# An early table load, unread matmuls in the first wait, and two pieces of set-up made later, in an eight-core kernel of attention, experts, a resampler and a ternary feed-forward layer

## The diff under test

- ScalarE does an unread Exp of a constant tile right after it has issued its DMAs, so its function table is loaded there.
- TensorE does seven unread matmuls (128x128 weights, 512 columns, bfloat16) as soon as the bfloat16 identity is made, and two more after the turn of tile 0 and of tile 1. They write a bank that nothing has been put in yet.
- GpSimd makes the routing constants only after VectorE has written the first `z`. In step 2 it does the power for tile 2 ahead of `k_wide` of tile 0, where it did it behind.
- VectorE makes the bias rows at the end of step 2, behind `z` of tile 2, where it made them at the start of step 2.

```diff
--- before.py
+++ after.py
@@ setup
+    first_exp = m.sb("first_exp", [P, 16])
...
+    def scalar_first(act):
+
+        act.wait_ge(filled, 1)
+        act.activation(first_exp[:], half_pow[:], ACT.Exp)
+
+    def warm_tensor(pe, bank, count):
+
+        for _ in range(count):
+            pe.matmul(bank[:].rearrange("p (r n) -> p r n", r=4), ident_b[:],
+                      ident_b[:].rearrange("p (o n) -> p o n", o=1).broadcast_to([P, 4, P]), start=True, stop=True)
+
@@ causal_attention, vector
         for s in range(NT + LAGS):
-            if s == 2:
-
-                dve.wait_ge(bv_turned, 1)
-                dve.tensor_tensor(b_out[:], ps_out[0:1, 0:D], bo[:], ALU.add).then_inc(b_out_done, 1)
-                three_rows(dve, b_out[:], b_rest[:], b_rows, b_out_done, 1)
             if live(s, 0):
...
                 dve.tensor_scalar(z[:, b, :], xres[:, t, :], mean_var[:, b, 0:1], rstd[:, b, :],
                                   ALU.subtract, ALU.mult).then_inc(z_done, 1)
+            if s == 2:
+
+                dve.wait_ge(bv_turned, 1)
+                dve.tensor_tensor(b_out[:], ps_out[0:1, 0:D], bo[:], ALU.add).then_inc(b_out_done, 1)
+                three_rows(dve, b_out[:], b_rest[:], b_rows, b_out_done, 1)
@@ causal_attention, gpsimd
         for s in range(NT + LAGS):
+            if s == 2:
+                t, b = s, s % 2
+                pool.wait_ge(norm_steps, 3 * (t + 1))
+                pool.tensor_tensor(rstd[:, b, :], var_eps[:, b, :], c.half_pow[:, 0:1], ALU.pow).then_inc(rstd_done, 1)
             if live(s, 2):
...
-            if live(s, 0):
+            if live(s, 0) and s != 2:
                 t, b = s, s % 2
                 pool.wait_ge(norm_steps, 3 * (t + 1))
                 pool.tensor_tensor(rstd[:, b, :], var_eps[:, b, :], c.half_pow[:, 0:1], ALU.pow).then_inc(rstd_done, 1)
...
             if s == 0:
+                pool.wait_ge(z_done, 1)
                 c.routing_constants(pool)
@@ causal_attention, tensor
     def tensor(pe):
+        pe.wait_ge(c.picked, 2)
+        c.warm_tensor(pe, ps_pT[0], 7)
         c.basic_ready(pe)
...
                 pe.transpose(ps_T[:, P:2 * P], ctx_rows[:, t, :], c.ident[:]).then_inc(xc_turned, 1)
+                if t < 2:
+                    c.warm_tensor(pe, ps_pT[0], 2)
@@ build, scalar
             c.load(act)
             attn.loads(act)
+            c.scalar_first(act)
             attn.scalar(act)
```

More of the change, by code:

```diff
@@ L198, in setup @@
     stage.count_tensor, stage.count_vector = count_tensor, count_vector
+    stage.scalar_first, stage.warm_tensor, stage.picked = scalar_first, warm_tensor, picked
     return stage
```

## The program it belongs to

```python
x = x + tanh(g_xattn[0]) * attention0(layernorm(x), ctx, ctx)      # 16 heads of width 8, causal, 64 rows
x = x + tanh(g_ffn[0])   * experts(layernorm(x))                    # 8 experts of width 512, best 2 of each row
x = x + tanh(g_xattn[1]) * perceiver(ctx, layernorm(x), mask)       # 16 heads of width 64, keys from ctx and x
x = x + tanh(g_ffn[1])   * ternary_ffn(x)                           # quantized rows and weights, width 512
```

## Where the time went without the edit

| what | value |
|---|---|
| time, median of 3 runs | 391.82 us (391.0 to 410.69) |
| the profiled execution: its time, the span on its slowest core | 394.45 us, 392.7 us (core 0) |
| spans of the eight cores | 384.9 to 392.7 us |
| granted TensorE clock of the cores, mean over the span | 0.903 (core 0) to 0.922 |
| busy share: PE, DVE, ACT, POOL | 82%, 71%, 63%, 50% |

### Profiler output for the unedited kernel

The page is one execution under the profiler, slowest core; times in us unless marked ns, Lnnn a source line. Parts: engine busy times, 40 slices in busy tenths (PEclk is TensorE's granted clock), DMA queues, the critical chain, the costliest instruction groups (busy, mean ns, idle before and its releaser), DMA issues. The chain is left out here.

```text
span 392.7 us, 9571 instructions; the slowest of 8 cores (384.9 to 392.7 us)
## 1 busy us (share of the span) xinstructions
PE 323.5 (82%) x3357; PEld 231.7 (59%) x3357; DVE 280.8 (71%) x698; ACT 247.3 (63%) x660; POOL 194.6 (50%) x231
## 2 busy tenths in 40 slices
PE   0779888611999999877789999999999999997652
PEld 0446556501577777434567677776877777666521
DVE  2587768787497777335657878889899988966463
ACT  0568767515566665033869896979989898874232
POOL 4478767323533320148655666857676464602120
PEclk9999899555899999998969999999999999998655
DMA  4613313382122391100000000000000000000000
GB/s 124 211 53 102 102 52 102 100 213 91 47 49 55 56 41 36 28 20 13 3 13 3 2 16 2 15 4 15 2 16 8 3 8 3 8 2 9 1 7 21
DMA packets 12228, 16.22 MB, mean 41 GB/s; under 512 B 1955, under 2 KB 9254, under 8 KB 12182
## 3 DMA queue, kind: packets, MB, share of 16 engines
q1 hardware_dynamic: 9718, 12.53, 11.1%
q0 software_dynamic: 1248, 2.56, 5.0%
q10 hardware_dynamic: 1216, 0.53, 0.5%
HBM read 13.05 MB, written 2.56 MB: 40 GB/s over the span
## 5 line engine op out<-in xcount | busy, mean ns | idle before, releaser
L1077 POOL TENSOR_TENSOR perceiver_rnorm<-perceiver_square_sums,half_pow 128x8 f32<-128x8 f32 x48 | 79.2, 1658 | 30.8 <-DVE perceiver_square_sums L1216 30.4
L1108 ACT ACTIVATE probs<-bank,perceiver_neg_peak 128x128 f32<-128x128 f32 x128 | 45.2, 368 | 3.1 <-DVE perceiver_neg_peak L1152 2.5
L1226 PE MATMUL bank<-w_h,perceiver_z_h 128*128 128x256 bf16 (+1 forms) x144 | 41.9, 291 | 1.7 <-DVE oT L1160 1.3
L1216 DVE TENSOR_REDUCE perceiver_square_sums<-perceiver_squares 128x8 f32<-128x512 f32 x48 | 31.5, 681 | 16.6 <-ACT perceiver_squares L1134 16.4
L1227 PE MATMUL bank<-w_l,perceiver_z_h 128*128 128x256 bf16 (+1 forms) x144 | 41.8, 290 | 0.0
L1228 PE MATMUL bank<-w_h,perceiver_z_l 128*128 128x256 bf16 (+1 forms) x144 | 41.7, 289 | 0.0
L836 POOL DMA_INDIRECT experts_rows_blk<-z_out,row_of x23 | 22.2, 964 | 36.6 <-PE bank L866 25.4
L1200 DVE SCALAR_TENSOR_TENSOR perceiver_qk_n<-perceiver_rnorm,bank 128x512 f32<-128x512 f32 x48 | 31.9, 682 | 7.5 <-POOL perceiver_rnorm L1077 7.4
L1134 ACT ACTIVATE perceiver_squares<-bank 128x512 f32<-128x512 f32 x48 | 27.7, 618 | 3.5 <-PE bank L1228 3.2
L1059 POOL DMA_INDIRECT perceiver_expert_y<-sorted_y,slot x16 | 15.9, 991 | 25.4 <-DMA sorted_y<-experts_rows_blk 21.7
L1108 ACT ACTIVATION_READ_ACCUMULATOR probs<-bank,perceiver_neg_peak 128x1 f32 x128 | 26.5, 207 | 0.0
(11 more groups left out here) (258 smaller groups left out, 914.9 us busy)
## 6 DMA issues: line engine op xcount, KB each, us to landing
attention_raw<-split_w SPq DMA_DIRECT2D x16, 480.0 KB, 3.5
sorted_y<-experts_rows_blk SPq DMA_DIRECT2D x23, 64.0 KB
ternary_raw<-tern_w SPq DMA_DIRECT2D x1, 768.0 KB, 5.9
z_out<-z_rows SPq DMA_DIRECT2D x8, 64.0 KB, 3.0
perceiver_w_out<-perc_out SPq DMA_DIRECT2D x1, 512.0 KB
out<-xres SPq DMA_DIRECT2D x8, 64.0 KB, 1.5
experts_rows_blk<-z_out,row_of POOLq DMA_INDIRECT x23
ctx_rows<-ctx ACTq DMA_DIRECT2D x1, 320.0 KB, 9.0
```

The lines of the kernel that those rows point to most:

```text
L1077: pool.tensor_tensor(rnorm[:, b], square_sums[:, b], c.half_pow[:, 0:8], ALU.pow).then_inc(rnorm_done, 1)
L1108: act.activation(probs[:, b, u], scores[:, u // 2, u % 2, :], ACT.Exp, bias=neg_peak[:, b, u:u + 1], accum_out=sums[:, b, u:u + 1]).then_i ...
L1216: dve.reduce_sum(square_sums[:, b], squares[:, b].rearrange("p (h d) -> p h d", d=D1), AX.X).then_inc(reduced, 1)
L1226: pe.matmul(out, s_h, w_h[:, cols], start=True, stop=False)
```

## Timing with the edit

Run time went up by 1.1%.

The changed kernel takes 396.16 us (median of 10 runs, 393.91 to 397.18) where the kernel before takes 391.74 us: a ratio of 1.0114, 95% interval 1.0086 to 1.0141. It is slower by 1.1%, some 4.4 us. The profiled execution took 396.85 us, its slowest core (core 5) 395.1 us; the cores' spans are 384.6 to 395.1 us, the granted clocks 0.886 to 0.926. In the two profiled executions the mean span of the eight cores went from 386.9 to 391.4 us. Executions in which the cores of one half of the chip run slower at a lower granted clock are left out of the ratios and of the means over all executions.

A forecast was written before the change was run, and what follows sets the result against it. Filling the first pipeline, up to VectorE's first row maxima (20.25 us before), was to count: 1.2 us gained (maxima near 19.0), less one held cast, taken as about 0.3 us gain, giving 391.5 us, range 387.0 to 395.5.

The forecast's parts named there:

- way to the other side: Start-up: both casts held, maxima near 22.5 us, TensorE idle and slow again, kernel at 394.5 us.
- the early table load: Tile 0: the table load (1.28 us) leaves the way between the turn and ScalarE's copy; little of it counts.
- the shorter first z: Tile 0: z, 0.97 us beside GpSimd's memsets, gets some 0.6 us shorter; little of it counts.
- tiles 1 and 2 waiting for their rows: Start-up: tiles 1 and 2 wait for rows of x until 11.45 us, so little of tile 0's 1.9 us counts.
- one cast is held, the faster scores pay for it: At 14 to 20 us: one bias cast held, costing up to 1.9 us, offset by faster scores; gain about 0.3 us.
- middle case: Between no cast held and two held: one is held, and the kernel gains about 0.3 us.
- The faster scores: First scores, with TensorE at its higher speed: about 1.1 us where they took 1.78.
- One for one: From the first row maxima on: a shift of the start reaches the kernel's end about one for one.

## Review

### Why the prediction was wrong

**The main cause.** The bias rows (a row of 128 numbers that TensorE needs before it makes the first scores) were moved behind the norm of tile 2, to where GpSimd's spreading of k for tile 1 (k_wide) and its first weight subtraction run, and the unread matmuls brought the first of these two forward. On core 5, the slowest, a cast and a subtraction of one row took 1.88 and 1.99 us, where they take 0.21 and 0.28 us alone; TensorE waited 5.35 us for them and was at 1.2 GHz behind that wait (granted clock 0.50), and the first row maxima moved from 9.6 to 12.1 us behind the landing of the input rows of tiles 1 and 2, as the mean of the cores. It is shown three ways: with the bias rows first again the changed kernel took 391.1 us instead of 396.2; with their late place kept but GpSimd's instruction held back until they were done, 393.1 us; and without the unread matmuls, when only one operation was held, 393.0 us.

**What was right.** The way to the other side was described: bias operations held beside k_wide of tile 1 and the weight subtraction, with TensorE idle and slow again. The norm z of tile 2 came earlier and was still held (1.91 us), and it ended 4.9 us behind the landing where about 5 was forecast. And the early table load and the shorter first z gained little: with only these, the later constants and the earlier power kept, the kernel took 393.4 us, a ratio of 1.0004. The reason that was given, tiles 1 and 2 waiting for their rows, is only part of it: on a core whose rows landed at the same time as before, the product for the bias rows started 1.9 us earlier, and this let the bias rows, left in their old place, run unheld ahead of GpSimd's instruction. The prediction did not see that, and so not that their move had become needless.

**The step that failed: "one cast is held, the faster scores pay for it".** The prediction took this middle case, with a gain of 0.3 us, and set the case of two held operations aside as the way to the other side, at 394.5 us. Three things are wrong in it.

- The number held. Two operations were held on six of the eight cores of the profiled execution. On the other two, cores 0 and 3, TensorE was at the lower level when it projected tile 1 (1.06 us for the last four matmuls, 0.61 at the higher level), and it was one. The number hangs on when k_wide of tile 1 starts, and that hangs on TensorE's speed, which the same change raised. The prediction used the higher speed for the gain in the scores but not for the earlier start of the instruction that does the holding.
- The sum. The faster scores were already in the start of the maxima without a held cast (19.0 us), so they could not pay a second time. One held cast of up to 1.9 us gives up to 20.9 us by the prediction's own numbers, some 0.6 us later than the 20.25 us before, and not 0.3 us earlier.
- The price of one held operation. Without the unread matmuls one was held on all eight cores, and the first maxima stood 11.1 us behind the landing. Where none was held and TensorE was at its higher level (four cores of the kernel with GpSimd held back) it was 8.0 us. That is 3.1 us for one: 1.7 us are the held operation, and nearly all the rest is TensorE, which made the two mask matmuls and the scores in 1.01 and 1.99 us instead of 0.59 and 1.09. The kernel was 0.3% slower than before. For two held the prediction had the maxima at 22.5 us, which is 11.05 us behind the landing on its core; they stood 12.5 to 12.8 us behind it on the six cores.

Two smaller terms were short as well: the five bias operations, none held, take 1.4 us and not 1.1, and from their end to the maxima it is 1.8 us at TensorE's higher level and 3.2 at the lower, where the sum had 1.4.

**The faster scores did not come.** They were forecast at 1.1 us and took 1.99 us on seven of the eight cores and 1.68 on the eighth. The unread matmuls did not keep TensorE at its higher level up to there. On core 5 the first seven had ended by 5.6 us, two more ran from 9.26 us, and the projection of tile 0 at 11.26 us still ran at the lower level (1.06 us for its last four matmuls); that of tile 1 ran at the higher level, and behind the wait of 5.35 us TensorE was at the lower one again. A short wait is no safe side either: with GpSimd held back, TensorE waited 2.3 us on each of four cores, and the scores took 1.09 us on two of them, 1.81 and 1.99 us on the others.

**The baseline was an outlier.** The maxima at 20.25 us, which the sum started from, are those of the one core whose rows landed 2.6 to 3.4 us later than on the others; on the other seven they start at 17.8 to 18.2 us. As the mean of the cores the shift is 3.0 us (18.3 to 21.3), of which 0.45 us is a later landing in that execution.

**"One for one" was right for the cores' mean, and too little for the slowest.** Taken over all executions, the mean span of the cores changes by about 1.0 us for each us by which the first maxima move behind the landing (a straight line through the seven kernels, with one profiled execution each for the maxima): for the changed kernel 3.0 us more span for 2.5 us of shift. The time is that of the slowest core, and it grew by 4.4 us. Where the other 1.4 us come from was not settled; the kernel before alone differed by 0.4 us between the two sessions compared. The kernel with GpSimd held back shows the same from the other side: its maxima come 1 us earlier than before and its mean span is 1.1 us shorter, but its time is not (393.1 us, ratio 0.9985 to 1.0057).

**The range.** 387.0 to 395.5 us ended 0.7 us below the result, 396.2 us. Its upper end left 1.0 us above the time for two held casts, 394.5 us, and that case came true on most cores with the maxima later than it had them.

### What to carry to other kernels

Before a small operation is moved to a "free" place in one engine's order, look at what the neighbouring engine runs at that place, and at whether the rest of the change moves that neighbour too. Here the late bias rows cost 0.3% without the unread matmuls, the unread matmuls cost nothing with the bias rows in their old place, and the two together cost 1.1%. An operation of 0.2 us that gates TensorE was best kept ahead of GpSimd's instructions of 1.9 us; making the long one wait for it was worth 3.1 us here. When several parts of a change act on one start-up, ask whether one part has already done what the next one is for. Take the baseline of a start-up stage from several cores, counted from the landing of the data, not from the slowest core alone. And add up a forecast so that each gain stands in it once.

### What the runs showed of the hardware

The operations that were held were not only the casts and the z operation. A tensor_tensor of VectorE with both inputs in SBUF, the cores' main on-chip memory, was held too (1.99 us beside the weight subtraction, 2.03 us beside k_wide; 0.28 us alone). One with an input in PSUM, the memory that TensorE writes its results to, and a reduction from PSUM, were not, beside the same GpSimd instruction, here on core 5 of the changed kernel (`bank` is in PSUM):

```profile
28.42 1.90 POOL L455 TENSOR_TENSOR attention_k_wide<-attention_kT,head_mask 128x1024 f32<-128x1024 f32 x1 [0.78 <-ACT attention_qT L531]
...
28.98 0.69 DVE L364 TENSOR_TENSOR attention_below<-bank,attention_peak 128x512 f32<-128x512 f32 x1
29.59 0.68 DVE L360 TENSOR_REDUCE attention_peak<-bank 128x8 f32<-128x512 f32 x1
```

The Trainium skill, "SBUF — State Buffer", section "Who interferes with whom", says that a VectorE instruction with two SBUF inputs contends with a GpSimd instruction that reads SBUF, and that one with at most one SBUF input, outside the two-port modes, does not. The traces agree with both: 1.99 us for the first kind, 0.69 us, its usual time, for the second.

The hold lasted to the end of the GpSimd instruction, whatever the VectorE operation's size: in the changed kernel a row of 128 numbers was delayed by 1.4 to 1.7 us. The one that started second waited. In the kernel before with nothing changed but the bias rows late, on core 3, the last bias operation started at 15.65 us and took its usual 0.28 us, and k_wide, recorded from 15.67 us, took 2.02 us instead of 1.90; the same pair took the same on all seven cores where no bias operation was held.
